# Four graph layers on one core: two subtractions of the second layer's value split on GpSimd

**Trace summary.** The page is one execution under the profiler, slowest core; times in us unless marked ns, Lnnn a source line. Parts: engine busy times, 40 slices in busy tenths (PEclk is TensorE's granted clock), DMA queues, the critical chain, the costliest instruction groups (busy, mean ns, idle before and its releaser), DMA issues.

```text
span 1801.0 us, 34718 instructions
## 1 busy us (share of the span) xinstructions
PE 1371.1 (76%) x13403; PEld 1020.8 (57%) x13403; DVE 1369.8 (76%) x4083; ACT 1191.1 (66%) x1609; POOL 1016.5 (56%) x962
## 2 busy tenths in 40 slices
PE   1001488798979898798969888788879897889975
PEld 0000366477556666576547666566657665667654
DVE  5622388898879887898879887988879875983486
ACT  2200357795669847885779846985779656984595
POOL 2777757676576657567575557566676657300000
PEclk9999699898999899898999899898989899989988
DMA  4625232613261134213251235214251124000000
GB/s 161 167 51 52 51 96 57 109 38 92 48 124 35 41 96 86 72 39 97 50 121 37 43 92 105 55 33 107 46 108 33 45 49 52 22 13 1 1 1 12
DMA packets 73885, 114.31 MB, mean 63 GB/s; under 512 B 16723, under 2 KB 50646, under 8 KB 73686
## 3 DMA queue, kind: packets, MB, share of 16 engines
q0 software_dynamic: 29696, 60.88, 19.9%
q1 hardware_dynamic: 43990, 50.95, 8.7%
HBM read 103.37 MB, written 8.39 MB: 62 GB/s over the span
## 4 chain that ended last, share of the span: by engine, by line
PE 39%; DVE 29%; ACT 19%; issue 7%; POOL 5%; DMA 0%; SPq 0%; POOLq 0%; ACTq 0%; DVEq 0%; another core or an unknown queue 0%
ACT pos L610 6%; PE ps_a L1021 5%; DVE pos L1344 5%; PE ps_m L982 5%; PE ps_e L955 4%; POOL gathered L435 4%; PE ps_e L857 4%; ACT vp_sb L596 4%; DVE best_in L1128 3%; PE ps_a L911 3%; DVE gathered L1231 3%; PE ps_m L1009 3%; PE ps_a L974 3%; ACT h L537 3%; DVE v_sb L1422 2%
## 5 line engine op out<-in xcount | busy, mean ns | idle before, releaser
L435 POOL DMA_INDIRECT gathered<-feature_table,idx x832 | 889.1, 1069 | 448.2 <-issue 253.7
L610 ACT ACTIVATE pos<-ps_e,big_dst 128x1024 bf16<-128x1024 f32 x552 | 565.0, 1209 | 25.8 <-DVE pos L1352 13.2
L1344 DVE TENSOR_TENSOR pos<-pos,mask_t 128x1024 bf16<-128x1024 bf16 x512 | 325.6, 687 | 10.0 <-ACT pos L610 9.8
L1021 PEld LDWEIGHTS ps_a<-vp_sb,pos 128*128 128x128 bf16 x4096 | 210.8, 103 | 32.0 <-DVE pos L1344 18.4
L1021 PE MATMUL ps_a<-vp_sb,pos 128*128 128x102 bf16 x4096 | 225.8, 218 | 0.0
L429 POOL TENSOR_TENSOR all_out<-all_out,recip 128x1024 f32<-128x1024 f32 x8 | 15.4, 1928 | 302.0 <-DVE recip L1441 302.0
L1231 DVE TENSOR_TENSOR gathered<-gathered 128x128 f32<-128x128 f32 (+2 forms) x256 | 128.6, 523 | 60.1 <-DMA gathered<-feature_table,idx 55.6
L857 PE MATMUL ps_e<-h_t,src_bc 128*128 128x512 f32 x288 | 139.8, 608 | 0.0
L955 PE MATMUL ps_e<-v_sb 128*128 128x512 f32 x256 | 132.1, 598 | 9.6 <-ACT v_sb L667 9.6
L1390 DVE CUSTOM_DVE_ANT_0 pos<-ps_e,pos 128x1024 f32<-128x1024 f32 x64 | 78.1, 1220 | 76.7 <-ACT pos L678 73.6
L982 PE MATMUL ps_m<-pos 128*128 128x128 f32 x1024 | 128.1, 280 | 8.5 <-DVE xres L1405 8.5
(11 more groups left out here) (192 smaller groups left out, 2512.5 us busy)
## 6 DMA issues: line engine op xcount, KB each, us to landing
adj_sb<-in_adj SPq DMA_DIRECT2D x32, 1024.0 KB, 16.9
gathered<-feature_table,idx POOLq DMA_INDIRECT x832
xin<-in_x SPq DMA_DIRECT2D x8, 512.0 KB, 8.7
x<-in_x SPq DMA_DIRECT2D x8, 512.0 KB, 4.1
feature_table<-h SPq DMA_DIRECT2D x8, 512.0 KB, 5.7
out_x<-xres SPq DMA_DIRECT2D x8, 512.0 KB
over_rows<-feature_table,over_idx POOLq DMA_INDIRECT x96, 5.4
w_sb<-in_w SPq DMA_DIRECT2D x1, 128.0 KB
```

The lines of the kernel that those rows point to most:

```text
L435: pool.indirect_dma_start(out=out, out_offset=None, in_=tables[parity], in_offset=bass.IndirectOffsetOnAxis(ap=index, axis=0)).then_inc(do ...
L610: act.activation(pos[:, head % 2, j, :], wide_e[head % 2 if g else 1], ACT.Relu, bias=big_dst[:, j, head:head + 1], scale=STEEP).then_inc( ...
L1021: last = pe.matmul(tiles_a[:, t, 0:6 * W], pos[:, head % 2, j, rows(t)], vp[1][:, j, head, :, :].rearrange("p k w -> p (k w)"), start=Fals ...
L1344: dve.tensor_tensor(here, here, mask_t[:, j, :], ALU.min).then_inc(pos_ready, 1)
```

**Timings so far.**

| what | before |
|---|---|
| median of 3 runs | 1802.78 us (1801.9 to 1803.38) |
| the profiled execution's own time | 1802.9 us |
| its span | 1801.0 us |
| busy: TensorE / VectorE / ScalarE / GpSimd | 1371.1 / 1369.8 / 1191.1 / 1016.5 us |
| chain that ended last: TensorE, VectorE, ScalarE, GpSimd | 39%, 29%, 19%, 5% of the span |
| mean granted TensorE clock | 0.935 |

**Reference program.**

```python
Wh = jnp.einsum('bnd,fd->bnf', h, W)
src = Wh @ a[:F_, 0]
dst = Wh @ a[F_:, 0]
e = src[:, :, None] + dst[:, None, :]
e = jnp.where(e > 0, e, ALPHA * e)
e = jnp.where(adj > 0, e, NEG_INF)
attention = jax.nn.softmax(e, axis=-1)
h_prime = jnp.einsum('bij,bjf->bif', attention, Wh)
```

**Change tried.** From the second graph on, the two differences of the second layer's split are made by GpSimd and no longer by VectorE. GpSimd makes them after `finish` of the graph before, between the gathers of the second and the third tile; for the last graph, which has no gathers beside it, between the last two `finish`. The first graph is split as before. Operands, order of the parts and semaphores that are signalled stay the same.

```diff
+            def split_first(b):
+
+                at = b * GROUP_COUNT
+                pool.wait_ge(v_ready, at + 1)
+                pool.wait_ge(part_ready, at * 2 + 1)
+                values = v[0][:, :, 0, :]
+                pool.tensor_tensor(values, values, vp[0][:, :, 0, 0, :], ALU.subtract).then_inc(rest_ready, 1)
+                pool.wait_ge(rest_ready, at + 1)
+                pool.wait_ge(part_ready, at * 2 + 2)
+                pool.tensor_tensor(vp[0][:, :, 0, 2, :], values, vp[0][:, :, 0, 1, :], ALU.subtract)\
+                    .then_inc(parts_done, 1)
+
             def gather(out, parity, index, done):
@@ -494,6 +506,7 @@
                     if t == 1 and finishing:
                         finish(nb - 2)
+                        split_first(nb - 1)
                     if t == T - 3:
                         rest(nb, parity, 0)
@@ -513,6 +526,7 @@
             for b in range(B - 2):
                 gathers(b + 2, b % 2, False, True)
             finish(B - 2)
+            split_first(B - 1)
             finish(B - 1)
@@ -1477,10 +1491,12 @@
                 first_positive(b, 0)
-                split(b, 0, 0)
+                if b == 0:
+                    split(b, 0, 0)
                 first_positive(b, 1)
                 first_other(b, 0, 1)
-                split_last(b, 0, 0)
+                if b == 0:
+                    split_last(b, 0, 0)
                 first_positive(b, 2)
```

**After the run.** Change in run time: +1.4%.

| | before | after |
|---|---|---|
| median | 1802.81 us | 1826.56 us |
| lowest to highest (4 runs each) | 1801.9 to 1803.38 us | 1826.12 to 1830.99 us |
| span of the profiled execution | 1801.0 us | 1824.3 us |
| busy: VectorE / GpSimd | 1369.8 / 1016.5 us | 1367.8 / 1051.9 us |

The ratio after to before is 1.0137, with a 95% interval of 1.0121 to 1.0154: the kernel became slower by 22 to 28 us. The predicted 1831 us is 4 us above the measured median, which lies in the stated range of 1818 to 1846 us.

What follows compares the result with a forecast made beforehand. It took one engine-to-engine chain between graphs as the bound: products 2 x (4.2 - 2.32) = 3.8 us later, about 4 with hand-overs, 7 x 4 = 28 us over seven graphs, so 1831 us, range 1818 to 1846.

Steps and rivals of the forecast that it cites:

- The cause: Between two graphs, two VectorE subtractions of 2.32 us lie on the end-setting chain; a longer subtraction moves TensorE's products by its growth.
- The price on GpSimd: GpSimd's subtraction of 2,064 numbers, scaled from its 1,024-number rows: 3.9 to 4.4 us, say 4.2, against VectorE's 2.32.
- VectorE's freed time: VectorE gains 4.6 us a graph, counted as nothing because its next work on the path waits for the products.
- The later gathers: The third tile's gathers on GpSimd start some 12 us later, hidden by its later 13.5 us wait for indices.
- The strongest rival: GpSimd's subtraction matches VectorE's 2.3 us and VectorE's earlier comparisons save 1 us a graph, giving 1796 us; faster 0.04.

**Why the prediction was right.**

**The cause.** The prediction said that the two subtractions lie on the path that sets the end, so that the products move by all that a subtraction grows. That is what happened. The kernel became slower, 1826.56 us after 1802.81 us, because the two subtractions stand in line on that path, each behind one of ScalarE's two conversions and with TensorE's products behind the second, and GpSimd needs 4.09 and 3.94 us for them where VectorE needed 2.31 us for each. With about 0.1 us more at each hand-over to GpSimd, the way from the start of ScalarE's first conversion to the first product grew from 8.62 to 12.26 us in each of the seven graphs from the second on, and 7 x 3.64 = 25.5 us is within the measured 22 to 28 us. The rest of the way from graph to graph did not grow (1329.3 us in sum before, 1328.0 us after). With the numbers that GpSimd subtracts halved, in a kernel that leaves out the other half of the subtractions, the way to the first product was as long as before (8.48 us against 8.62 us) and so was the time, 1802.62 us beside 1803.28 us. With the second of the two subtractions given back to VectorE that way was 1.90 us longer than before, and the kernel took 1818.86 us.

**The price on GpSimd.** The prediction scaled GpSimd's rows of 1,024 numbers (1.93 and 2.17 us) to 2,064 and said 4.2 us; 4.09 and 3.94 us were measured. Scaling by the number of elements held because little of the duration is fixed: 1,032 numbers took 2.14 us and 2,064 took 4.09 us, which gives an estimate of 1.9 ns a number and about 0.2 us beside. The sum was 4 us a graph and is 3.64; over seven graphs that is 2.5 of the 4.4 us between 1831 and 1826.56 us, and the rest is less than the interval of the measurement. The Trainium skill, page "GPSIMD Engine Reference", section "Elementwise — side-by-side cycle accounting", gives 4497 ns on GpSimd and 2293 ns on VectorE for an addition of two tensors of 2,048 float32 numbers, 1.96 times as long. This case agrees in kind: 4.09 us against 2.31 us for 2,064 numbers with one bf16 operand, 1.77 times, and it is the measured ratio that counts here.

**VectorE's freed time.** The prediction counted nothing for the 4.6 us that VectorE gained in each graph, as its next work on the path waits for the products. The nothing held, but not only for that reason. Its wait for the first results of the products grew from 13.7 to 32.0 us in total, as the prediction's reason would have it; but most of the freed time never came, as VectorE's mask operations were held up meanwhile (below), which was not foreseen. Where the hold-up of the first mask was taken away by another form of the comparison, VectorE was busy for 18.5 us less than with the change and the kernel still took 1825.02 us, so the stated reason is right by itself.

**The later gathers.** The prediction said that the third tile's gathers, some 12 us later, would be hidden by GpSimd's 13.5 us of idle time before the next indices. They started 11.6 us later, and 7.2 us of that idle time were left. With nothing changed but the gathers held back by 14.5 us, the kernel took 1803.12 us beside 1803.28 us, no loss.

**What the prediction left out.** It did not foresee that GpSimd's subtraction holds up the operations with which VectorE makes the 0/1 masks for the products: one of 0.73 us took 4.44 us in each graph, another of 0.69 us took up to 1.52 us. This cost little or nothing, as the first of these masks was ready at 424.2 us and its first reader, the products, could not start before 429.76 us, when part 2 of the values was there. With the first two of these masks made by a comparison with PSUM (the memory that TensorE writes its sums to), which was not held up, the kernel still took 1825.02 us. That the hold-up fell where nothing waited was luck for the forecast, which had no term for it.

**The other side.** The strongest rival, at 1796 us, wanted a GpSimd subtraction of 2.3 us and earlier comparisons that save 1 us a graph. Neither came: the subtraction took 4.09 us though its numbers lie in longer runs than those of the rows it was scaled from, and the masks were not what the products waited for.

**What to carry to other kernels.**

Moving work to an idle engine can only help where the busy engine is what the kernel waits for. Here the limit was a chain of hand-overs, where an operation costs its latency whoever makes it: 2 x 2.31 us became 4.09 + 3.94 us, and VectorE, which was relieved, was held up or waited in the time that it gained. Read the price on the new engine from its nearest rows by number of elements, multiply by the times that it stands in line, and ask what the freed engine does next before counting its gain. Busy time is a poor witness of such a move: VectorE's fell by 2.0 us though 32 us of work had left it, because the time in which its operations were held up counts as busy.

**What the runs showed of the hardware.**

VectorE's mask operations on two tensors in SBUF (the on-chip memory that holds the kernel's tiles) and GpSimd's subtraction did not run side by side: the operation that began 0.2 us after GpSimd's took 4.44 us in the place of 0.73 us and ended 0.55 us after GpSimd was done, and with GpSimd's subtraction halved to 2.14 us it took 2.49 us. VectorE's comparisons with one operand in PSUM were not slowed beside it: where two of them ran inside GpSimd's first subtraction, they took 1.2 us each. The Trainium skill, page "SBUF — State Buffer", section "SBUF: two separate sides", calls the pair of ports that the two engines share an exclusive lock, which the first to start holds for its whole instruction, and counts a VectorE operation with two SBUF inputs among the contenders when GpSimd's operation reads SBUF. These traces agree, by the numbers above.

It goes the other way, too. Before the change, two of GpSimd's gathers took 2.52 and 2.74 us beside VectorE's subtractions (420.13 to 422.44 and 424.44 to 426.75 us), while most took 0.94 us:

```profile
419.50 0.94 POOL L435 DMA_INDIRECT gathered<-feature_table,idx  x1 [0.30 <-issue]
420.74 2.52 POOL L435 DMA_INDIRECT gathered<-feature_table,idx  x1 [0.30 <-issue]
423.57 0.94 POOL L435 DMA_INDIRECT gathered<-feature_table,idx  x1 [0.30 <-issue]
424.81 2.74 POOL L435 DMA_INDIRECT gathered<-feature_table,idx  x1 [0.30 <-issue]
```

So the gathers gained by the change, off the path: all 832 took 889.1 us in total before it and 868.4 us after it, and 868.6 us where they alone were held back until VectorE's subtractions were over. GpSimd's busy time grew by 35.4 us, though 56 us of subtractions came to it.
